# Splitting the second layer's up-weights ahead of the layer boundary, with a new order of steps

### What is the reference?

```python
x = x + L0_gnn(layernorm(x), adj)        # two 128<->256 products with batch norm
x = x + L0_ffn(layernorm(x))             # top 2 of 8 experts
x = x + L1_gnn(layernorm(x), adj)        # two graph products, then LSTMs over 1..4 steps
x = x + L1_ffn(layernorm(x))             # top 2 of 8 experts
# an expert:  y = gelu(x @ W1[e] + b1[e]) @ W2[e] + b2[e]     W1: 128x512, W2: 512x128
```

### Which lines change?

Each second-layer W1 is loaded and split beside first-layer blocks, in two steps for each expert (17 `v` marks), and both halves are stored to `W1_split` in DRAM. After the last first-layer block's result is stored, two transfers load them over `W1h` and `W1l`. The last result of a group stands ahead of the next group's first loads. All three slot buffers are filled with zeros before the first scatter. The routing of group 1 precedes the LSTM weights. The scale of the token splits is folded into the normalisation, so that a chunk is split by one operation on each engine instead of four in layer 0, and undone in the logits. `ORDER` is new.

```diff
-ORDER = ("............................z.....z....x..xx.xx.z.xzz.z.zxxxx......xx.xx.x.x.xxx..x..x..x.x...xx..x."
-         "x.x....xxz..y.xx.xxxxxxxx.yxxxxxkxxzkxxxzxs.xx.zxz..zzx..xxxxxxxxxxxxxzx.x.xxx.x.xx..xxx.zx.xxxxxxxx"
-         "x.xx.x.y...xyyxxx..yxxk..xx..xkx.xs.xx.....k.x..xx..xx..x..x..xk..x..xxx..xs.x.xx..x..xx.x.....x..xx"
-         "y..xx..xk.x.xxx..xx..x..xxxy..k..xx..x..xxx.xx.x..x..xs...x.xx...x....x.x...xx.xxxz......x..xzx..xx."
-         ".x.zxz.yy....vvy..k.z.vv..kz.v.s..vv..v.k...y..xx..xxx..k..xx....xy..xxx..x..x.y.xxs.yx.xx.x.k...k.x"
-         "..xx..xx.y.kx.x.xxkx..xx..x..xxx..x..x..x..xx..x.x.xs..x............x...x.xzzzzxz.x.s....x..xx..xzx."
-         "...xx..x..x..xxx..x....x.x.xx.x.y...y.x..xx.y.xykx..y..xxx..x..xkx..xxx..x..kx..x..xxx.xx.xx.....x.."
-         ".x..x...xx.xyxxxxxxxxxxxkzxxzxkxxxxxxxzzxxxxxxyxxxxyykxxxyxxxxxxxykxxxxxxxxxxxxxxxxxxxxxkxkxxkyxxxxx"
-         "xxx.ykkkyyykkk")
+ORDER = ("..................z..............vzv..xx..xx..vx.x.zxxx..z.z..x...xxxxxxz..xzvvxx.x.xxzv..xx....x.x."
+         ".xxx.x..v..y...y....xxxxxx...xxxkxxx.xxxxkxxx.xxszxxz.z...x.xxvx.xzxxxx.xx.xxxx.xxxxxxxzxzz.xxx.xx.x"
+         "xx.xvxxzvxxx..xx.y..y.xxx..x..xxk.x.xxykyxxs.xx.x.x..k..k.x..xx..xx..xy..xx..x..xx.v.xxvx..x..sx.yx."
+         "x..vxx...k...x..xx..xx..x.vx.xx..kx..x..xxx..xxs..xx..x..xx..xx..x..v.x........x...x...xxx.xx.z....z"
+         ".x..vzzxx.v.xxx...x.xxx.zz.x.yy.....y.y.k.x.x..kxxxs.xx.....xy.y.xx..xxk..kx.x.yxx.y.x..x..xxsx..xx."
+         ".x....xx.x....k.x..xx..xx..xk..xs.x.xx....x..x....x..xx.x...x.........x.....x...xx.xxxz.z..kz..k.x.z"
+         ".xx..xx..xs.x.xxx.zz...x.yy.....xxx..x..xxx.yx.....xyxk..xx..kxx..x.x.xx..xy..yx..xxx..x..x..x..xx.x"
+         ".xx.....x....x.x..x.x.zxxxxxxzxxxxxzxxxxxxxkxzxxxkkxxxxxyyxxxxxxxxxxkxxxxxxxyxxxyxxx.xxxxxxxxxkxxxxx"
+         "xxkxxxxxyykxkyyykkkykkk")
...
-    steps = [("A",)] + prep(0) + [("W",)]
-    for i in range(1, NL0):
+    steps = [("A",)] + prep(0) + prep(1) + [("W",)]
+    for i in range(2, NL0):
...
+    def result_step(n):
+
+        return [("D", n)] + ([("SW",)] if n + 1 == NB0 else [])
...
             if half % 2 == 0:
+                if late is not None:
+                    plan += result_step(late)
+                    late = None
                 if n in FIRST:
...
-        if late is not None and (half % 2 == 1 if mark == "x" else mark in "kvy"):
-            plan.append(("D", late))
+        if late is not None and mark in "ky":
+            plan += result_step(late)
             late = None
...
-            def load_weights(e):
-                if e >= 2:
-                    sp.wait_ge(weights_low, E + e - 1)
-                sp.dma_start(wstage1[e % 2], fW1[1][e]).then_inc(swap_loaded[e % 2], 16)
-                if e == 1:
-
-                    sp.wait_ge(down_done, NB0)
-                    sp.dma_start(W2[:, :, :, :], fW2[1].rearrange("e (t p) d -> p e t d", p=P))\
-                      .then_inc(down_weights_loaded, 16)
-                    sp.wait_ge(result_ready, NB0)
-                    sp.dma_start(eb2[:, :, :], fb2[1].partition_broadcast(P)).then_inc(down_bias_loaded, 16)
+            def split_weights(k):
+                e, use = divmod(k, 2)
+                if use:
+                    return
+                if e > 0:
+                    sp.wait_ge(weights_low, E + e)
+                    for low in range(2):
+                        sp.dma_start(W1_split[low][:, e - 1, :], split1[low]).then_inc(split_stored, 16)
+                if e < E:
+                    sp.dma_start(wstage1, fW1[1][e]).then_inc(expert1_loaded, 16)
+
+            def swap_weights():
+                sp.wait_ge(split_stored, 2 * 16 * E)
+                sp.wait_ge(up_done, 2 * NB0)
+                for low in range(2):
+                    sp.dma_start((W1l if low else W1h).rearrange("p e t c -> p (e t c)"),
+                                 W1_split[low].rearrange("p e h -> p (e h)")).then_inc(split_loaded, 16)
+                sp.wait_ge(down_done, NB0)
+                sp.dma_start(W2[:, :, :, :], fW2[1].rearrange("e (t p) d -> p e t d", p=P))\
+                  .then_inc(down_weights_loaded, 16)
+                sp.wait_ge(result_ready, NB0)
+                sp.dma_start(eb2[:, :, :], fb2[1].partition_broadcast(P)).then_inc(down_bias_loaded, 16)
...
-            pool.wait_ge(weights_high, 3)
+            pool.wait_ge(weights_high, E)
...
-            fill_slots(0)
-            fill_slots(1)
+            for i in range(BUFFERS):
+                fill_slots(i)
...
-                if inst < BUFFERS - 2 and t0 + 4 == end:
-                    fill_slots(inst + 2)
...
-                        pe.wait_ge(slots_ready, 1)
+                        pe.wait_ge(slots_ready, 2)
...
-                        pe.wait_ge(weights_low, 2 * E)
+                        pe.wait_ge(split_loaded, 2 * 16)
...
-                act.activation(lxT[q % 2][:, 0:4 * P], bank(q % 2), ACT.Copy, scale=SC).then_inc(router_high, 1)
-                v, x4 = lnh[t0 // 4], lnx[:, q % 4 * 4:q % 4 * 4 + 4, :]
-                if l == 0:
-                    for t in range(4):
-                        z = t0 - first + t
-                        last = act.activation(v[:, t, 0:D], x4[:, t, :], ACT.Copy, scale=stat[:, 7, z:z + 1])
-                else:
-                    last = act.activation(v[:, :, 0:D], x4, ACT.Copy, scale=SC)
+                act.activation(lxT[q % 2][:, 0:4 * P], bank(q % 2), ACT.Copy).then_inc(router_high, 1)
+                last = act.activation(lnh[t0 // 4][:, :, 0:D], lnx[:, q % 4 * 4:q % 4 * 4 + 4, :], ACT.Copy)
...
-            def load_weights(e):
-                if e == 0:
-
-                    act.wait_ge(up_done, 2 * NB0)
-                high_half(1, e, wstage1[e % 2])
+            def split_weights(k):
+                e, use = divmod(k, 2)
+                if use:
+                    act.wait_ge(expert1_loaded, 16 * (e + 1))
+                    if e > 0:
+                        act.wait_ge(split_stored, 2 * 16 * e)
+                    act.activation(split1[0], wstage1, ACT.Copy, scale=SC).then_inc(weights_high, 1)
...
+            def split_weights(k):
+                e, use = divmod(k, 2)
+                if use:
+                    dve.wait_ge(weights_high, E + e + 1)
+                    stt(split1[1], wstage1, SC, split1[0], ALU.mult, ALU.subtract).then_inc(weights_low, 1)
...
-                stt(z(1), z(0), -1.0, prstd[:, 0, 0:nt], ALU.mult, ALU.mult).then_inc(deviations_ready, 1)
                 if l == 0:
                     link(tt(z(7), root_in[:, 0, 0:nt], prstd[:, 0, 0:nt], ALU.mult))
-                    stt(z(7), z(7), SC, prstd[:, 1, 0:nt], ALU.mult, ALU.mult).then_inc(second_norm_ready, 1)
+                    link(stt(z(7), z(7), SC, prstd[:, 1, 0:nt], ALU.mult, ALU.mult))
+                    link(tt(z(5), z(7), prstd[:, 0, 0:nt], ALU.mult))
+                    mark(dve.reciprocal(z(6), z(7)))
+                else:
+                    mark(ts(z(5), prstd[:, 0, 0:nt], SC, None, ALU.mult))
+                    ch.wait()
+                stt(z(1), z(0), -1.0, z(5), ALU.mult, ALU.mult).then_inc(deviations_ready, 1)
...
-                v, x4 = lnh[t0 // 4], lnx[:, q % 4 * 4:q % 4 * 4 + 4, :]
-                if l == 0:
-                    if t0 == first:
-                        dve.wait_ge(second_norm_ready, inst + 1)
-                    for t in range(4):
-                        z = t0 - first + t
-                        last = stt(v[:, t, D:2 * D], x4[:, t, :], stat[:, 7, z:z + 1], v[:, t, 0:D],
-                                   ALU.mult, ALU.subtract)
-                else:
-                    last = stt(v[:, :, D:2 * D], x4, SC, v[:, :, 0:D], ALU.mult, ALU.subtract)
+                v = lnh[t0 // 4]
+                last = tt(v[:, :, D:2 * D], lnx[:, q % 4 * 4:q % 4 * 4 + 4, :], v[:, :, 0:D], ALU.subtract)
...
+                if l == 0:
+                    link(tt(sm, sm, bc(stat[:, 6, 0:nt], E), ALU.mult))
```

More of the change, by code:

```diff
@@ L151, in step_order @@
               "s": iter([("S", u) for u in range(UNITS)]),
-              "v": iter([("V", e) for e in range(E)])}
+              "v": iter([("V", k) for k in range(2 * E + 1)])}
     half, late = 0, None
@@ L201, in graph_moe_kernel @@
         slots_in = [dram(f"slots_in{i}", (BUFFER_BLOCKS[i] * BLK, 2 * D), F16) for i in range(BUFFERS)]
+        W1_split = dram("W1_split", (2, P, E, H), F16)
         slots_out = [dram(f"slots_out{i}", (BLOCKS[i] * BLK, D)) for i in range(NI)]
@@ L308, in graph_moe_kernel @@
         assert NLSTM * 4 * D <= used[0]
-        wstage1 = [area(H) for _ in range(2)]
+        wstage1 = area(H)
+        split1 = [area(H // 2).bitcast(F16) for _ in range(2)]
         hf = [area(HT * BLK)]
@@ L347, in graph_moe_kernel @@
         expert_loaded = sem("expert_loaded")
-        swap_loaded = [sem(f"swap_loaded{i}") for i in range(2)]
+        expert1_loaded = sem("expert1_loaded")
+        split_stored = sem("split_stored")
```

(62 more changed lines are left out.)

### What does the profiler show before the change?

The page is one execution under the profiler, slowest core; times in us unless marked ns, Lnnn a source line. Parts: engine busy times, 40 slices in busy tenths (PEclk is TensorE's granted clock), DMA queues, the critical chain, the costliest instruction groups (busy, mean ns, idle before and its releaser), DMA issues. The chain is left out here.

```text
span 1290.7 us, 25066 instructions
## 1 busy us (share of the span) xinstructions
PE 1053.7 (82%) x7641; PEld 845.9 (66%) x7641; DVE 747.2 (58%) x2155; ACT 703.8 (55%) x1563; POOL 534.6 (41%) x592
## 2 busy tenths in 40 slices
PE   6889358978999799899897589898698899898940
PEld 4653346867988668678764457777566768797940
DVE  7857787645234656467846755676945467622232
ACT  3756464843566456566654456565556466544410
POOL 2400165767743730000077774000076662276555
PEclk9989558989999899999898898999799999998985
DMA  6640263343444321112225232111122234356632
GB/s 166 214 145 0 65 197 86 103 111 101 115 93 78 77 56 42 28 43 46 51 67 167 84 84 67 29 46 42 32 77 66 76 84 87 73 138 139 137 96 75
DMA packets 180120, 112.45 MB, mean 87 GB/s; under 512 B 105898, under 2 KB 162432, under 8 KB 180000
## 3 DMA queue, kind: packets, MB, share of 16 engines
q1 hardware_dynamic: 159488, 65.06, 20.5%
q0 software_dynamic: 20512, 45.84, 12.4%
HBM read 33.11 MB, written 55.44 MB: 69 GB/s over the span
## 5 line engine op out<-in xcount | busy, mean ns | idle before, releaser
L676 POOL DMA_INDIRECT arena<-slots_out,slot x256 | 248.6, 971 | 155.9 <-issue 97.8
L661 POOL DMA_INDIRECT slots_in<-hid,slot x208 | 204.4, 982 | 252.8 <-DVE slot L1582 189.3
L1206 ACT ACTIVATE hid<-ps,bsum 128x256 f32<-128x256 f32 (+2 forms) x312 | 155.8, 565 | 129.3 <-PE ps L946 88.2
L854 PE MATMUL ps<-hid,W1h 128*128 128x256 f16 x680 | 192.2, 283 | 16.2 <-DMA hid<-slots_in 15.2
L855 PE MATMUL ps<-hid,W1h 128*128 128x256 f16 x680 | 192.2, 283 | 0.0
L1159 ACT ACTIVATE arena<-ps,eb 128x256 f32<-128x256 f32 x340 | 136.8, 474 | 101.2 <-PE ps L856 97.5
L856 PE MATMUL ps<-hid,W1l 128*128 128x256 f16 x680 | 191.9, 282 | 0.0
L1159 ACT ACTIVATE hid<-ps,eb 128x256 f32<-128x256 f32 x340 | 136.5, 473 | 97.7 <-PE ps L856 93.6
L870 PE MATMUL ps<-W,arena 128*128 x1360 | 170.6, 280 | 9.6 <-DVE hid L1604 9.6
L1604 DVE TENSOR_TENSOR hid<-ps,eb 128x256 f32<-128x256 f32 x170 | 72.1, 424 | 182.1 <-PE ps L870 167.1
L661 POOL DMA_INDIRECT slots_in<-arena,slot x48 | 46.4, 966 | 304.6 <-DVE slot L1582 290.9
(11 more groups left out here) (251 smaller groups left out, 1863.1 us busy)
## 6 DMA issues: line engine op xcount, KB each, us to landing
slots_out<-hid SPq DMA_DIRECT2D x170, 128.0 KB
slots_in<-zero POOLq DMA_DIRECT2D x45, 256.0 KB, 6.1
arena<-in_L_ffn_W SPq DMA_DIRECT2D x16, 256.0 KB, 3.1
arena<-slots_out,slot POOLq DMA_INDIRECT x256
out<-x_tok SPq DMA_DIRECT2D x16, 256.0 KB
slots_in<-hid,slot POOLq DMA_INDIRECT x208, 2.3
hid<-slots_in SPq DMA_TRANSPOSE x170
eb<-in_L_ffn_b SPq DMA_DIRECT2D x2, 512.0 KB, 11.8
```

Of the source, the lines that this page charges most:

```text
L661: pool.indirect_dma_start(slots_in[b], bass.IndirectOffsetOnAxis(ap=slot[:, l, k, t:t + 1], axis=0), lnh[t // 4][:, t % 4, :], None).then_ ...
L676: pool.indirect_dma_start(ygat[:, t % (4 * RINGC), k, :], None, slots_out[inst], bass.IndirectOffsetOnAxis(ap=slot[:, l, k, t:t + 1], axis ...
L854: mm(o, wh, b[:, 0:BLK], start=True, stop=False)
L1206: act.activation(gate[:, gt, 0:w], ps[:, gt, 0:w], ACT.Tanh, scale=(1.0 if gt == 2 else 0.5) / (SC * HSC), bias=bsum[:, (p - 1) * 4 + gt:( ...
```

### How long did it take before?

| what | value |
|---|---|
| median of 3 runs | 1289.23 us (1289.14 to 1291.54) |
| the profiled execution's own time, and its span | 1292.49 us, 1290.7 us |
| TensorE busy | 1053.7 us, 82% |
| VectorE, ScalarE, GpSimd busy | 747.2, 703.8, 534.6 us |
| mean granted TensorE clock | 0.919 of full speed |
| DMA moved | 112.45 MB, 87 GB/s on average |

### What was expected?

The prediction took TensorE to bound the kernel, losing time where it lacks work. Boundary 12 + clock 2 + start 6 + token splits 3 - splits' traffic and waits 2 = 21 us gave 1268 us, range 1250 to 1284.

### Did it help?

Change in run time: +0.71%.

The changed kernel takes 1301.71 us (median of 7 runs, 1294.43 to 1305.76) against 1291.54 us for the kernel before on the same chip: a ratio of 1.0071, 95% interval 1.0044 to 1.0098. It is slower. The profiled execution took 1300.4 us.

The account below looks back on a forecast made before the run.

Parts of the forecast that it names:

- the idle 22.2 us are the prize: Layer boundary, 696 to 750 us: TensorE idles 22.2 of 54 us; moving the weight swap out regains some 12 us.
- The two microseconds for the clock: Layer boundary: 2 us more gained through the clock, granted there at 0.81 and 0.92.
- The 6 us at the start: Kernel start: storing all zeros while GpSimd idles, up to 155 us, gives back 6 us of TensorE's block-load waits.
- The 2 us for splits and traffic: Eight weight splits: about 4 MB of added traffic and load-queue waits cost 2 us.
- The feared wait of about 3 us at each of eight splits: Load queue, in the slower case: waits for splits hold back block loads, losing about 3 us at each of eight.
- the prediction's 7.4 to 16 us: Layer boundary: reloading 2.1 MB takes about 7.4 us at 284 GB/s, about 16 at 132 GB/s.
- The 3 us for wider token splits: VectorE and ScalarE: fewer, wider token splits give perhaps 3 us.
- The slow case that the prediction told of: Split waits hold back block loads, late zeros the first scatter; gains eaten, near 1300 us; chance of slower 0.08.

### Why was the prediction wrong?

The prediction forecast 1268 us, faster by 21 us. The kernel came out 0.7% slower, at 1301.7 us.

**The step that failed: "the idle 22.2 us are the prize".** TensorE idled 22.2 of 54 us around the layer boundary, and the prediction took this idle time for time on the path (a gain of 12 us, and 2 more through the clock). But a recurrent unit ran there (unit 3 of eight, 0 to 7; each is the graph and LSTM steps of four sequences), a chain through TensorE, ScalarE and VectorE whose pace hangs little on how much else TensorE has to do. With its 10.5 blocks of expert work moved away, unit 5 of the kernel before took 80.5 us instead of 79.0, at a lower clock (0.81 against 0.98), and the kernel grew by 29.9 us, because those blocks then ran alone. The unit at the boundary took 82.3 us with the weight splits among its steps and 83.1 us without them. So the swap was hidden behind that chain, and moving it out paid nothing by itself. After the change TensorE is busier from 696 to 750 us (37.5 us, 31.8 before), so 5.7 us of idle time went and not 12, and the unit takes 88.0 us. The two microseconds for the clock failed too: the granted clock at 696 to 735 us went from 0.81 to 0.78.

Idle time of TensorE beside a unit is worth something only if fewer blocks are left to run outside the units, at 2.8 us each. The new order puts 4.5 blocks more beside the unit at the boundary and 3 fewer beside unit 5; in the routing before the boundary's unit 5.5 run instead of 8, behind the last unit 40 instead of 41.5. The first of these shows (that routing took 6.5 us less), the second doesn't, and the unit at the boundary and the wait behind it took back more.

The Trainium skill, in "Perfetto Trace Analysis", section "Identifying the Most-Contended Engine", says to find the engine with the highest occupancy and to optimise it first. By occupancy that is TensorE, 82% busy here. Inside a unit the rule doesn't help: with the blocks taken out of it TensorE was 65% busy, and the unit was no faster.

**The main cause of the slower time is the new order of steps.** The same code with the old order measured 0.9998 of the kernel before, with the new one 1.0071 and, on another chip, 1.0052. Executions at the same clock don't overlap: at a mean of 0.911 to 0.918 all ten with the old order took 1291.6 to 1297.7 us, eleven with the new one 1298.7 to 1305.8, on chips where the kernel before was faster (1291.5 and 1294.9 us against 1296.2). One result doesn't fit yet: the new order with splits and reload left out measured 1.0010 (0.9991 to 1.0030). Five of its ten executions had a clock of 0.918 or more, against four of fourteen of the changed kernel; whether the splits cost that clock or it is scatter is not shown, so how much of the loss needs the splits as well stays open. In the traces the 7.9 us stand at the end of the last unit, and the 199 us after it are equal, with 1.5 blocks fewer to run. They are made of unit 0 (2.5 us more), unit 2 (1.1), unit 3 (5.7), the wait before unit 4 (4.8) and unit 6 (3.4), less 1.8 us won before unit 0, 6.5 in the routing before unit 3 and 2.1 in unit 4; the rest is under 1 us. What stands at the boundary comes again in every trace:

| | four kernels with the old order there | four with the new order |
|---|---|---|
| unit 3 took | 82.0 to 83.1 us | 87.0 to 88.5 us |
| wait before unit 4 | 3.4 us | 7.9 to 8.7 us |
| end of unit 2 to the start of unit 4 | 127.2 to 128.4 us | 131.4 to 136.2 us |

What makes unit 3 longer is not shown; it runs beside 8 blocks where it ran beside 3.5, so blocks beside a unit may not be free. The wait before unit 4 has a visible reason, VectorE's place in the order. Its timeline in the kernel before shows the second combination, the first step of unit 4's norm, the turn back of unit 3 and the normalisation that unit 4 starts with:

```profile
715.01 2.32 DVE L1616 SCALAR_TENSOR_TENSOR x_tok<-arena,wts,x_tok 128x128 f32<-128x128 f32 x8
721.00 0.17 DVE L1269 TENSOR_TENSOR cstat<-bn_raw 128x8 f32<-128x8 f32 x1
728.86 0.69 DVE L1705 SCALAR_TENSOR_TENSOR x_tok<-ps,x_tok 128x512 f32<-128x512 f32 x1
731.88 1.10 DVE L1639 TENSOR_SCALAR hid<-x_tok,cstat,bn_raw 128x128 f32<-128x128 f32 x4
```

and in the changed kernel:

```profile
727.49 2.30 DVE L1630 SCALAR_TENSOR_TENSOR x_tok<-arena,wts,x_tok 128x128 f32<-128x128 f32 x8
730.93 0.16 DVE L1279 TENSOR_TENSOR cstat<-bn_raw 128x8 f32<-128x8 f32 x1
734.50 1.28 DVE L1719 SCALAR_TENSOR_TENSOR x_tok<-ps,x_tok 128x512 f32<-128x512 f32 x2
737.58 1.20 DVE L1653 TENSOR_SCALAR hid<-x_tok,cstat,bn_raw 128x128 f32<-128x128 f32 x4
```

In the old order the combination and the norm stand among unit 3's last steps; in the new one they stand behind its last step, and VectorE works on them from 727.5 to 734.5 us before it takes up the turn back. The unit's first matmul then waits 4.9 us for the normalisation. VectorE doesn't wait for data before the combination, but it could not have stood much earlier: the gathers that feed it stand behind all scatters of the next group in GpSimd's queue and go out at 713.7 to 722.6 us, where they went out at 701.2 to 710.1 before, ahead of the last sixteen scatters. No run moved the combination or the gathers alone. It is not the reload: with splits and reload left out the wait for the normalisation is 4.8 us and unit 3 takes 87.0.

**The 6 us at the start were there, and didn't last.** The first block starts 14.6 us earlier (172.7 against 187.3 us), more than predicted. But block 15 is only 8.3 us earlier, and block 46 starts at 407.0 us in both: with the new order TensorE stands 10.6 us before block 15 (7.4 before), whose scatter isn't done. At the end of unit 0 the changed kernel has no lead (440.7 against 440.1 us, and 440.9 in a second trace); the three kernels with the new code and the old order up to there are 4.6 to 11.3 us ahead (435.5, 434.3 and 428.8 us).

**The results ahead of the next loads were given no price.** The change puts the last result of a group ahead of the next group's first loads. With the new code in the old order this moved one result; the loads behind it went out 4.9 us later and TensorE waited 5.5 us for them. With that result put back the kernel measured 0.9966 of the kernel before, without 0.9998. So the start's gain and this loss about cancelled; the two ratios are of two chips, and their intervals just overlap (0.9946 to 0.9986, 0.9980 to 1.0017). In the new order it doesn't explain the loss: TensorE waits 0.6 us there.

**The 2 us for splits and traffic stay open.** Under the new order the kernel without splits measured 1.0010 and with them 1.0052 and 1.0071, while their traces agree within 2 us; the one without is of its second slowest execution of ten. The feared wait of about 3 us at each of eight splits didn't come; SyncE's only wait for a split, in the whole changed kernel, is

```profile
SPq L574 <- DVE arena L1446: 3.5, 1, 3.5
```

The two reloads landed 5.9 and 8.5 us after their issue, against the prediction's 7.4 to 16 us. The 3 us for wider token splits were not measured alone; ScalarE and VectorE are 8.9 and 5.2 us less busy over the whole kernel. The slow case that the prediction told of, zeros holding up the first scatter, didn't come either: the zeros were issued by 108 us and the scatter started 7 us earlier. The prediction's time for that case, about 1300 us, is near the measured one by luck.

### What carries over to other kernels?

Before idle time of the busiest engine is called a prize, ask what else runs in that stretch and whether that would be shorter: equal chunks of work that take equal time beside much and beside little filler (79.0 us beside 10.5 blocks, 82.3 beside 3.5) are a chain that sets its own pace, though filler may cost it something (88.0 us beside 8 blocks in the new order). Then count the blocks that are left outside that chain, for only those can be saved. Follow a gain through milestones of that chain; a lead at one engine's first instruction (14.6 us here) is worth only what reaches the last one. And when a change comes with a new order, time the two apart: here the parts without the new order, and with one result put back behind the loads, measured 0.34% faster than the kernel before.

### What did the runs show of the hardware?

The granted clock was at one of two levels, 1.2 or 2.4 GHz, and it fell after waits of TensorE: behind the 5.5 us wait for block 116, where the result stood ahead of the loads, the mean from 1000 to 1010 us was 0.66, and a matmul of 128x256 that took 0.27 us before the wait took 0.42. The unit without blocks ran at a mean of 0.81, with them at 0.98. When it falls differs between executions of the same instructions. Up to unit 2 the old-order kernel and the one that goes over to the new order there have the same steps in the same order; the stretch from block 0 to block 15, first in the one, then in the other:

```profile
174.00:262.80 88.80, 68.50 (x587) 61.05 (x587) 62.64 (x175) 50.19 (x113) 49.50 (x52) 0.87 0.39 101
```

```profile
172.40:257.30 84.90, 65.20 (x587) 58.20 (x588) 61.78 (x174) 50.06 (x113) 50.41 (x52) 0.94 0.40 106
```

587 matmuls each, a clock of 0.87 and 0.94, and 3.9 us between them; at the end of unit 2 the two stand 5.6 us apart (600.2 and 594.6 us). A lead of 5 us in a single trace of this kernel is therefore not yet a cause. The times of one kernel go with its clock in the same way: of twenty executions of the kernel before on one chip, the five below 1290 us had a mean clock of 0.922 to 0.926, the five above 1296 us one of 0.913 to 0.918. This spread, 9 us, is about as large as the loss that was measured.

The Trainium skill, in "TensorE: Matmul & The Clock Gate", section "Part 1: The HAM clock gate", says that one and the same kernel has a different number of slow matmuls at its start from run to run. The two rows above show a scatter of the same kind in the middle of a kernel; what sets it off no run here shows.
